# A finer clock for VectorE in a compile-time layout, the other role behind the branch, and a rearranged border between attention and network

## The diff under test

The layout gets a clock for VectorE. Each piece for it (eviction, division, mask, statistics, normalisation) is now put in when it becomes ready and when VectorE is free, with its own length, and what TensorE waits for ends a LINK later; statistics (A) become pieces of their own behind the eviction, so another piece can go between. At the border, W units take the other banks (the waves move from ps_s[0], ps_s[1] to ps_s[1], ps_s[2]); the second half of W 7 goes between the two last tiles' products; T(qt-2) moves behind W(qt, 1); three waves instead of one stand between the last two T units; one wave is put between the first pass's last Y unit and its last normalisation. The waits of the units on exp and of the first two silus on the transposing DMAs are split. The last block of rows is normalised and stored in two halves, one from SyncE's queue and one from ScalarE's, and the wait for both stands behind the branch. On all five engines the branch tests for role 1, so that role 0 has the Else body, which lies last (one of five shown).

```diff
-    SCORES, PRODUCTS, CHANGE, EXP, MASK, EVICT, DIVIDE = 1, 0.28, 0.5, 4.7, 1.5, 5, 6
+    SCORES, PRODUCTS, CHANGE, EXP, MASK, EVICT, DIVIDE, STATS, NORM = 1, 0.28, 0.5, 4.72, 1.5, 3.5, 3.2, 3.6, 4
+    LINK = 1.2
     def __init__(self, role):
...
         norms = {}
-        todo = []
-        clock = act = 0
+        clock = act = dve = 0
         exp_end = {}
-        exp_ready = {}
+        mask_end = {}
+        later = []
         bank_free = o_free = 0
         ready = []
+        def on_dve(when, long, what):
+            nonlocal dve
+            for x in sorted(x for x in later if x[0] <= when):
+                later.remove(x)
+                dve = max(dve, x[0]) + x[1]
+                self.dve.append(x[2])
+                if x[2][0] == 'M':
+                    mask_end[x[2][1]] = dve + self.LINK
+            if what:
+                dve = max(dve, when) + long
+                self.dve.append(what)
+            return dve + self.LINK
+        def seen(h):
+            m = h // 4
+            if not self.diagonal(h):
+                return exp_end[m] + self.LINK
+            if m not in mask_end:
+                when, long, _ = next(x for x in later if x[2] == ('M', m))
+                return max(dve, when) + long + self.LINK
+            return mask_end[m]
         for g in range(self.steps):
...
                 self.act.append(('X', m))
-                exp_ready[m] = act + 1
                 if m in self.masked:
-                    todo.append((act, ('M', m)))
-                    exp_ready[m] += self.MASK * sum(self.diagonal(h) for h in self.tiles[m])
+                    later.append((act + self.LINK, self.MASK * sum(self.diagonal(h) for h in self.tiles[m]),
+                                  ('M', m)))
             for qt in norms.get(g - 1, ()):
                 self.act.append(('R', qt))
-                todo.append((act + 3, ('N', qt)))
+                later.append((act + 4, self.NORM, ('N', qt)))
             clock += self.CHANGE
...
             while queue or ready and (clock < begin + STEP * self.EXP or len(ready) > LAG):
+                on_dve(clock, 0, None)
                 may_u = queue and (queue[0][1] > 0 or clock >= bank_free)
                 p_time = 0
                 if ready:
-                    p_time = exp_ready[ready[0] // 4]
+                    p_time = seen(ready[0])
                     if self._first(ready[0]):
...
                     if last == self.size(u):
-                        todo.append((clock, ('E', no)))
-                        bank_free = clock + self.EVICT
+                        bank_free = on_dve(clock + self.LINK, self.EVICT, ('E', no))
+                        if u[0] == 'W':
+                            later.append((dve + 0.1, self.STATS, ('A', no)))
                         if u[0] == 'W' and u[2] == 1:
...
                     if block is not None:
-                        todo.append((clock, ('D', block)))
-                        o_free = clock + self.DIVIDE
+                        o_free = on_dve(clock + self.LINK, self.DIVIDE, ('D', block))
             clock += self.CHANGE
         self.late_p = ready + [h for m in here for h in self.tiles[m]]
-        self.dve += [what for _, what in sorted(todo, key=lambda x: x[0])]
+        on_dve(max([x[0] for x in later], default=0), 0, None)
         done = {what for what in self.dve if what[0] == 'N'}
...
         role = self.role
-        ring = itertools.cycle((0, 2, 1))
+        ring = itertools.cycle((4, 3, 0))
         def unit(*u):
             self._unit(*u, bank=next(ring))
-        unit('W', NROWS, 0)
-        for h in self.late_p:
-            block = self._products(h)
-            if block is not None:
-                self.dve.append(('D', block))
+        for half in range(2):
+            unit('W', NROWS, half)
+            for h in self.late_p:
+                if (h in self.tiles[-1]) == (half == 1):
+                    block = self._products(h)
+                    if block is not None:
+                        self.dve.append(('D', block))
         for qt in self.late:
...
             if qt > NROWS:
-                unit('T', qt - 2)
                 unit('W', qt, 0)
                 self.dve.append(('N', qt - 1))
-            unit('W', qt, 1)
+                unit('W', qt, 1)
+                unit('T', qt - 2)
             self._waves(w)
...
         self.dve.append(('N', role.nset - 1))
-        self._waves(w)
+        self._waves(w, w + 1, w + 2)
         unit('T', role.nset - 1)
-        w += 1
+        w += 3
         q0 = 0
...
                 self.act.append(('R', role.nset + qt))
+            if half == 0:
+                self._waves(w)
+                w += 1
             self.dve.append(('N', role.nset + qt))
...
         self.dve.append(('E', u))
+        if unit[0] in 'WY':
+            self.dve.append(('A', u))
     def done(self, *unit):
...
     ps_o = bank_o[:, 0:260].rearrange("p (q h f) -> p q h f", q=2, h=2)
-    unit_banks = [ps_u[:], ps_s[2][:, 0, :], ps_s[2][:, 1, :]]
+    unit_banks = [ps_u[:], ps_s[2][:, 0, :], ps_s[2][:, 1, :], ps_s[0][:, 0, :], ps_s[0][:, 1, :]]
     def sem(name):
...
                              transpose=True).then_inc(sem_ot[b % NOUT], 16)
-            for j in range(role.nset):
+            last = role.nset - 1
+            for j in range(last):
                 sp.wait_ge(sem_n, role.nset + j + 1)
                 sp.dma_start(y[j * 128:(j + 1) * 128], y2[:, j % ny2]).then_inc(sem_y[j % ny2], 16)
+            sp.wait_ge(sem_n, role.nset + last + 1)
+            sp.dma_start(y[last * 128:(last + 1) * 128, 0:512], y2[:, last % ny2, 0:512]).then_inc(sem_last[0], 16)
             for i in range(ny2):
-                sp.wait_ge(sem_y[i], 16 * len(range(i, role.nset, ny2)))
+                sp.wait_ge(sem_y[i], 16 * len(range(i, last, ny2)))
         def gpsimd_program(pool):
...
                 for ec in range(NEC):
-                    inst = pe.matmul(ps_s[w % 2][:, 0, 0:n], wgb[:, i % 4, ec, :], x1T[:, ec, q:q + n],
+                    inst = pe.matmul(ps_s[1 + w % 2][:, 0, 0:n], wgb[:, i % 4, ec, :], x1T[:, ec, q:q + n],
                                      start=(ec == 0), stop=(ec == NEC - 1))
...
                 for ec in range(NEC):
-                    inst = pe.matmul(ps_s[w % 2][:, 1, 0:n], wub[:, i % 4, ec, :], x1T[:, ec, q:q + n],
+                    inst = pe.matmul(ps_s[1 + w % 2][:, 1, 0:n], wub[:, i % 4, ec, :], x1T[:, ec, q:q + n],
                                      start=(ec == 0), stop=(ec == NEC - 1))
...
                         pe.wait_ge(sem_ev, seen_ev)
-                    if first == 0 and plan.bank[no] and no >= plan.nfirst:
-                        pe.wait_ge(sem_exp, ntile)
+                    if first == 0 and plan.bank[no] >= 3 and (ntile - 1) // 3 * 3 + 1 > seen_exp:
+                        seen_exp = (ntile - 1) // 3 * 3 + 1
+                        pe.wait_ge(sem_exp, seen_exp)
                     if unit[0] == 'W':
...
                 else:
-                    if no == 0:
+                    if no < 2:
                         for b in range(NPAIR * nblock - NOUT, NPAIR * nblock):
-                            act.wait_ge(sem_ot[b % NOUT], ot_count(b))
+                            if b % NOUT // 2 == no:
+                                act.wait_ge(sem_ot[b % NOUT], ot_count(b))
                     act.wait_ge(sem_g, no + 1)
                     if no >= 2:
                         act.wait_ge(sem_h, no - 1)
                     n = plan.waves[no][2]
-                    act.activation(gs[:, no % 2, 0:n], ps_s[no % 2][:, 0, 0:n], AF.Silu,
+                    act.activation(gs[:, no % 2, 0:n], ps_s[1 + no % 2][:, 0, 0:n], AF.Silu,
                                    scale=1.0 / 127.0).then_inc(sem_silu, 1)
+            last = role.nset - 1
+            act.wait_ge(sem_n, 2 * role.nset + 1)
+            act.dma_start(y[last * 128:(last + 1) * 128, 512:EMB], y2[:, last % ny2, 512:EMB]).then_inc(sem_last[1], 16)
         def vector_program(dve):
...
                 dve.tensor_add(y1[:, qt % 2, cols], ps, xq_sb[xq_slot(qt)][:, cols]).then_inc(sem_ev, 1)
-                dve.wait_ge(sem_ev, no + 1)
-                statistics(y1[:, qt % 2, cols], half, qt)
             def down(unit, ps, no):
...
                         project(unit, ps)
+                elif what == 'A':
+                    kind, qt, half = plan.units[no]
+                    cols = slice(half * 512, (half + 1) * 512)
+                    dve.wait_ge(sem_ev, no + 1)
+                    if kind == 'W':
+                        statistics(y1[:, qt % 2, cols], half, qt)
+                    else:
+                        statistics(y2[:, qt % ny2, cols], half, role.nset + qt)
                 elif what == 'M':
...
                         src = dst = y2[:, (no - role.nset) % ny2]
-                    dve.tensor_scalar(dst, src, mv[:, no % 2, 0:1], rs[:, no % 2],
```

(43 more changed lines are left out.)

## The computation

```python
Q, K, V = x@Wq + bq, x@Wk + bk, x@Wv + bv       # 16 heads of 64
w = softmax(where(causal, Q@K.T / 8, -inf))
x = layernorm(x + (w@V)@Wo + bo)
h = silu(x @ (w_gate/127).T) * (x @ (w_up/127).T)   # 3072 hidden
x = layernorm(x + h @ (w_down/127).T)
```

## Baseline

| what | us |
|---|---|
| time, median of 3 runs | 1164.19 (1163.23 to 1164.82) |
| the profiled execution's own time | 1163.96 |
| its span, core 2 (slowest) | 1162.4 |
| spans of the even cores (role 0) | 1162.1, 1162.4, 1161.9, 1161.0 |
| spans of the odd cores (role 1) | 1156.8, 1154.7, 1157.0, 1155.9 |
| core 2: TensorE busy, whole span | 1120.3 (96%) |
| core 2: ScalarE, VectorE busy | 601.2 (52%), 379.1 (33%) |
| core 2, 35 to 520 us: TensorE busy of 485 | 468.88 |
| core 2, 580 to 600 us (border): TensorE busy of 20 | 16.95 |
| core 2, 600 to 1153 us: TensorE busy of 553 | 550.51 |
| core 2, 1153 us to the end: TensorE busy | 0.00 |

### One profiled run, no edit

The page is one execution under the profiler, slowest core; times in us unless marked ns, Lnnn a source line. Parts: engine busy times, 40 slices in busy tenths (PEclk is TensorE's granted clock), DMA queues, the critical chain, the costliest instruction groups (busy, mean ns, idle before and its releaser), DMA issues.

```text
span 1162.4 us, 28456 instructions; the slowest of 8 cores (1154.7 to 1162.4 us)
## 1 busy us (share of the span) xinstructions
PE 1120.3 (96%) x11377; PEld 676.2 (58%) x11486; DVE 379.1 (33%) x762; ACT 601.2 (52%) x723; POOL 98.0 (8%) x174
## 2 busy tenths in 40 slices
PE   7999999999999999999999999999999999999996
PEld 3676677767776676765555566665444444444442
DVE  1333323333333323336667422222333212111333
ACT  0599999989999998998845411111000211111000
POOL 4000000000000000114110211111000111110000
PEclk9999999999999999999999999999999999999998
DMA  9912100111010104269754964443111444450011
GB/s 131 166 21 44 31 9 13 21 37 28 10 30 10 29 9 85 91 116 261 148 127 94 162 94 72 73 69 64 51 43 49 89 74 73 74 82 10 37 55 58
DMA packets 51993, 79.61 MB, mean 68 GB/s; under 512 B 23248, under 2 KB 29520, under 8 KB 50960
## 3 DMA queue, kind: packets, MB, share of 16 engines
q0 software_dynamic: 28976, 64.10, 30.8%
q1 hardware_dynamic: 22880, 13.58, 4.1%
HBM read 110.17 MB, written 8.91 MB: 102 GB/s over the span
## 4 chain that ended last, share of the span: by engine, by line
PE 91%; issue 2%; DMA 2%; DVE 2%; ACT 1%; POOL 0%; POOLq 0%; DVEq 0%; ACTq 0%; SPq 0%
PE ps_s L860 15%; PE ps_s L866 15%; PE bank_o L838 11%; PE ps_s L806 11%; PE ps_s L779 10%; PE ps_u L735 7%; PE ps_u L714 6%; PE ps_u L725 5%; PE ps_u L779 5%; PE ps_u L756 3%; DMA x<-x 2%; PE ps_s L756 1%; ACT PT L905 1%; DMA o_allT<-o_nat 0%; PE ps_s L765 0%
## 5 line engine op out<-in xcount | busy, mean ns | idle before, releaser
L905 ACT ACTIVATE PT<-ps_s 128x1024 bf16<-128x1024 f32 x510 | 489.2, 1024 | 48.5 <-PE ps_s L806 41.7
L923 ACT ACTIVATE gs<-ps_s 128x384 bf16<-128x384 f32 (+1 forms) x120 | 64.0, 533 | 260.2 <-PE ps_s L860 260.1
L860 PE MATMUL ps_s<-x1T,wgb 128*128 128x384 bf16 (+1 forms) x953 | 195.6, 347 | 0.4
L866 PE MATMUL ps_s<-x1T,wub 128*128 128x384 bf16 (+1 forms) x952 | 195.3, 347 | 0.4
L838 PEld LDWEIGHTS bank_o<-V,PT 128*128 128x128 bf16 x4080 | 156.7, 97 | 47.5 <-issue 23.2
L838 PE MATMUL bank_o<-V,PT 128*128 128x65 bf16 x4080 | 177.4, 193 | 2.2 <-DVE PT L1010 1.7
L806 PE MATMUL ps_s<-Q2T,K2T 64*128 64x256 bf16 (+1 forms) x2736 | 158.1, 244 | 3.1 <-ACT PT L905 2.2
L1030 DVE TENSOR_TENSOR hT<-ps_s,gs 128x384 bf16<-128x384 f32 (+1 forms) x120 | 73.4, 611 | 266.7 <-PE ps_s L866 252.7
L860 PEld LDWEIGHTS ps_s<-x1T,wgb 128*128 128x128 bf16 x960 | 93.8, 98 | 83.4
L866 PEld LDWEIGHTS ps_s<-x1T,wub 128*128 128x128 bf16 x960 | 94.0, 98 | 82.5
L779 PE MATMUL ps_s<-wd_sb,hT 128*128 128x512 bf16 x541 | 120.2, 379 | 0.6
(11 more groups left out here) (66 smaller groups left out, 586.4 us busy)
## 6 DMA issues: line engine op xcount, KB each, us to landing
wgb<-wg POOLq DMA_DIRECT2D x48, 256.0 KB, 4.2
wub<-wu POOLq DMA_DIRECT2D x48, 256.0 KB, 5.1
xq_sb<-bo POOLq DMA_DIRECT2D x17, 512.0 KB, 6.5
xq_sb<-xq POOLq DMA_DIRECT2D x17, 512.0 KB, 13.7
y<-y SPq DMA_DIRECT2D x17, 512.0 KB, 2.6
wd_sb<-wd POOLq DMA_DIRECT2D x6, 1024.0 KB, 13.5
x<-x POOLq DMA_DIRECT2D x4, 1024.0 KB, 29.8
wk_sb<-wk POOLq DMA_DIRECT2D x8, 256.0 KB, 3.9
```

Of the source, the lines that this page charges most:

```text
L860: inst = pe.matmul(ps_s[w % 2][:, 0, 0:n], wgb[:, i % 4, ec, :], x1T[:, ec, q:q + n], start=(ec == 0), stop=(ec == NEC - 1))
L866: inst = pe.matmul(ps_s[w % 2][:, 1, 0:n], wub[:, i % 4, ec, :], x1T[:, ec, q:q + n], start=(ec == 0), stop=(ec == NEC - 1))
L905: act.activation(PT[:, no % NSLOT], ps_s[no % 3][:], AF.Exp, scale=SCALE).then_inc(sem_exp, 1)
L923: act.activation(gs[:, no % 2, 0:n], ps_s[no % 2][:, 0, 0:n], AF.Silu, scale=1.0 / 127.0).then_inc(sem_silu, 1)
```

## Measured

Change in run time: -0.7%.

| what | before | after |
|---|---|---|
| time, median, us | 1164.13 (6 runs) | 1156.14 (6 runs) |
| ratio to before, 95% interval | | 0.993 [0.9919, 0.9941] |
| span of the slowest core | 1162.4 (core 2) | 1154.1 (core 5) |
| mean span of the even cores | 1161.84 | 1153.10 |
| mean span of the odd cores | 1156.11 | 1153.12 |

One of the six runs of the changed kernel (1270.85 us, with lower granted clocks on the cores of one die) is left out of the ratio but not of the table's median; the other five lie between 1155.25 and 1156.68 us, with a median of 1155.71.

The account below looks back on a forecast made before the run. TensorE was taken to bound the kernel almost everywhere. Border, attention and tail terms brought even cores to 1154.7 us and odd to 1153.7; 1.6 us between span and time and a little for new waits gave 1157.0 us, range 1153.5 to 1160.8.

Parts of the forecast that it names:

- Border: Between attention and network: waits set off by the late first silu mostly go, -2.3 us on even cores, -1.5 on odd.
- most: At the border: most of TensorE's 1.79 us normalisation wait and 1.17 us eviction wait goes.
- Attention: In attention: an honest VectorE clock removes small TensorE waits, -2 us on even cores, -1.5 on odd.
- a third to a half: In attention: this share of small waits on exp (2.2 us), mask (1.7 us) and evictions may go, -2 us.
- the way past the other body: At the end of even cores: role 0's jump past role 1's body costs 2.9 us, which the swap removes.
- the halved store: At the end: storing the last block in two halves gives 0.5 us on both roles.
- mostly hidden: At the end of odd cores: the jump starts before the wait for the store, so it costs only +0.4 us.
- hidden under the loads: At the start: the jump is hidden under the loads of x; no cost was put in the sum.
- kept back for new waits: In the sum: a little time added for waits that the new order could make.
- The strongest way to slower: Attention and banks: repeated TensorE waits cost 8 us more than won, jump moves to odd cores; about 1167 us, slower 0.04.

## Review

### Why the prediction was right

The forecast was 1157.0 us (1153.5 to 1160.8); it took 1156.14. The time before was set by the even cores, which held role 0, and these won 8.7 us on the mean: 3.3 in the border between attention and network, 3.1 in the tail behind the last matmul, 1.7 in attention and 0.6 at the start. The odd cores won 3.0 us and now end with them. The 475.6 us of the even cores from the 21st silu to the last matmul, 41% of their span, did not move by a hundredth. The mechanisms of the forecast hold for the even cores. That its odd cores came out right is luck: they won more than forecast before the last matmul and lost what they were said to keep behind it.

**Border: the mechanism right, the size too small.** The forecast was -2.3 us on even cores and -1.5 on odd ones; measured -3.3 and -2.2. It held that the first silu's wait for the last transposing DMA went through VectorE's in-order list into TensorE. That is so, but it is the first of three causes. On core 2 the old border had three waits, 3.5 us in sum. The 1.79 us wait for a normalisation went with the split wait alone: in the old kernel it gave 1.3 us of border on either role (ratio 0.9987, 0.9976 to 0.9998). The 1.17 us wait at a W unit (a piece of the output projection) stayed then; with the new banks and the old order of units it is gone. It was for the copy of a T unit (transposes) out of the bank that the next W unit was to use. The third, 0.54 us before a T unit, came back when the old order of units and waves was put back; the even cores lost 0.7 us by it, the odd ones nothing. That makes 1.3 us for the split wait, 1.3 for the banks and 0.7 for the order on the even cores, and 1.3, 0.9 and 0 on the odd ones. The banks were not run alone: their share is what is left between two runs, and neither the old layout of attention (-3.3 us of border on even cores) nor the old order of the bodies (-3.2) touches it. In the new order the split wait is worth more still. With the one wait put back in the changed kernel the whole gain was gone (ratio to the kernel before 1.0001, 0.9991 to 1.0011): TensorE waited 2.1 to 3.4 us on the even cores and 6.5 to 7.9 us on the odd ones, for an eviction that stood behind the first wave's product. The forecast missed the third wait and took "most" of the other two, where all of both went.

The load of a table in front of that silu is in the chain too: 1.28 us from 590.86 us on. The Trainium skill, "ScalarE: Activation LUTs", section What ACT_TABLE_LOAD costs, gives about 1283 ns for the load and about 1380 ns for a drain. The trace agrees on the first; it shows no drain, since the silu began 0.01 us after the load's end, at 592.15 us, and the next load 0.02 us after that silu's end.

**Attention: right on even cores, low on odd ones.** Forecast -2 and -1.5 us; measured from the first exp to the last -1.7 and -2.6. With the old layout put back alone, only 0.3 and 0.6 remained, so the layout's clock for VectorE is worth 1.4 and 2.0 us. One piece of it can be seen whole: a mask behind an eviction and its statistics held TensorE for 0.87 us before (1.2 us with the old layout put back); in the change the mask stands between the two. The step that "a third to a half" of the small waits would go counted the waits on exp among them, and there it was wrong: on core 2 they went from 2.2 to 3.1 us. The waits on masks went from 1.7 us to none above 0.2.

**Tail of the even cores: the size right, its make-up only half seen.** Forecast -2.9 for the way past the other body and -0.5 for the halved store; measured -3.1 in all. That role 0 lost that way is shown: the swap of the bodies alone took 2.86 us off the even cores' tails. SyncE's sequencer records of core 2 in the kernel before (start, end, in us) show it, the branch at the end of the first body and the next instruction behind both bodies:

```
1159.50 1159.51 SP EVENT_SEMAPHORE
1159.56 1159.60 SP COMPARE_BRANCH
1162.14 1162.19 SP DRAIN
```

2.54 us lie between the two. The Trainium skill, "Advanced Engine Details and Errata", section Control Flow Timing, gives about 108 ns for a compare-and-branch; the record itself took 0.04 us here, and the price is what follows it when the target lies behind the other role's body. But with the bodies in the old order in the changed kernel, the even cores still won 1.75 of the 3.1 us, since the wait for the store now stands behind the branch and the way runs while the store is in flight. So the swap is worth 1.4 us in the change, not 2.9: the two parts take away the same microseconds. The 0.5 us for the halved store had no row behind it, and it was not tried by itself. Two differences give nearly the same for it: the swap alone leaves 0.25 us of the 3.1, and the odd cores, with the bodies put back and nothing behind theirs to pass, won 0.24. So it gave about half of what was forecast.

**Tail of the odd cores: wrong.** Forecast -0.1 us (+0.4 for the jump, -0.5 for the store), measured +1.4. The jump was said to be "mostly hidden" under the store. Alone the swap cost the odd cores 3.82 us (a way of 2.5 to 2.8 us behind the store's landing, a store that took 0.6 to 0.8 us longer to land, and a normalisation that started 0.35 us later); in the change it costs 1.67 (+1.43 against -0.24 with the bodies put back): some 2.1 us are hidden, the rest is not. ScalarE issues its half of the store last and must then make the way itself: its branch is at 1149.41 us on core 1, its next instruction at 1152.57. These 3.1 us are longer than the 2.2 us that its half took to land on the even cores. The 0.35 us are there too (the normalisation starts 3.05 us behind TensorE's last matmul in place of 2.70).

**Start: hidden, as forecast, but only in this order.** The even cores' first projection came 4.41 us late on core 2, and its first exp no later than before (38.72 us against 39.01). TensorE's two waits there for loads of x, 2.8 and 1.2 us before, are gone from its list: it stood for the jump in place of them. The same jump cost the odd cores over 7 us when the bodies were put back in the changed kernel, so the forecast's "hidden under the loads" held only for this order.

**The sum.** Forecast spans: 1154.7 (even) and 1153.7 (odd). Measured: 1153.4 for the slowest even core, 1154.1 for the slowest odd one. The even cores won 1.0 us more than forecast in the border and 0.6 at the start, and a little less in attention and tail. On the odd cores border and attention won 1.7 us more than forecast, tail and start together 1.8 less, which nearly cancels. The 0.7 us kept back for new waits was not needed. The strongest way to slower, a new order that makes TensorE wait over and over, did not come: TensorE's waits on its neighbours in core 2's border are gone, and no new one of more than 0.6 us is in the last eighth of attention.

### What to carry to other kernels

Where a buffer of the next phase lies on those of the last, split the wait by what each piece overlays: an in-order engine passes a single late DMA on to everybody behind it, and a wait that costs 1.5 us in one order can cost 7.6 in another (core 1's before, and with the wait put back in the new order). When two roles share a program, look at the tail of each: a wait for the last store belongs behind the branch (with the bodies in the old order the even cores' tails were still 1.75 us shorter), and a swap of the bodies by itself only hands the tail to the other role (-2.86 us on one, +3.82 on the other). A gain of one role counts only until the other one sets the end, so forecast both.

### What was not expected of the hardware

- The body that is jumped to starts late, and by very different amounts. TensorE's first projection stood 2.1 us (core 3) to 3.5 us (core 5) on odd cores in the kernel before, 3.2 to 4.4 us on even cores in the change, 3.4 to 5.5 us on even cores with the swap alone, and 9.3 to 11.4 us on all four odd cores of the changed kernel with the bodies put back. TensorE's branch record itself is 0.09 us long there where the body lies first, and where it lies second it goes on from about 5.9 us to somewhere between 12.65 and 15.50 us. On core 1 of the kernel with the bodies put back, x had landed at 10.81 us, the branch was done at 14.05 us, and TensorE went on at 21.86, 1.6 us after a 16 KB DMA of the instruction queue had ended (20.22 us). That it waited for instructions is likely and was not isolated. On core 1 of the kernel before such a DMA ended at nearly the same moment (19.53 us), and TensorE had been at work since 13.15 us; why it stood for it in one kernel and not in the other stays open.
- With the one wait for the transposing DMAs put back, a wait of 7.6 us on core 1 brought TensorE's granted clock to the lower level (1.2 GHz): the next unit of eight matmuls took 3.57 us in place of 1.89, the one behind it 2.59. The waits of 1.2 and 1.8 us in the old border did not: the profile has 1.00 for the granted clock from 580 to 600 us.
- The last normalisation started 0.35 us later, by TensorE's last matmul, on all four odd cores of every kernel in which role 1's body lay first, also with the swap alone, and on none with it last; the even cores never had it, in either order. On core 1 of the change it stood 1.14 us for ScalarE's result, on core 2 0.79 us, with the same instructions before it. What the 0.35 us are was not looked into.
- Where engines of a core were on the way past the other body while its last store was in flight, the store took longer to land. ScalarE's half took 3.0 to 3.4 us from its issue on the four odd cores of the change and 2.2 us on the four even ones; with the swap alone the whole store took 3.3 to 3.5 us on the odd cores, and 2.6 us before. What delays it is not shown.
